# Masks of the last part's scans split between ScalarE and VectorE, in a graph aggregation kernel

### What is the reference?

```python
seg_sum = jax.ops.segment_sum(edge_attr, row, num_segments=N)
seg_max = jax.ops.segment_max(edge_attr, row, num_segments=N)
cnt = jax.ops.segment_sum(jnp.ones((edge_attr.shape[0], 1), edge_attr.dtype), row, num_segments=N)
seg_mean = seg_sum / jnp.maximum(cnt, 1.0)
seg_max = jnp.where(cnt > 0, seg_max, 0.0)
h = jnp.concatenate([seg_sum, seg_max, seg_mean, u[batch]], axis=1)
h = jax.nn.relu(h @ W1 + b1)
return h @ W2 + b2
...
x = _layernorm(x + _L0_gnn_ref(...), axis=-1)
```

### What was edited?

The masks of the last part get buffers of their own, two for each kind (`pQ`), by turns of the pieces. VectorE makes only `keep` of a piece, in `keep_rows`: that of piece 0 ahead of all scans, and that of piece c + 1 between the sums and the maxima of piece c. ScalarE makes `keepm` from it (`part_masks`, by two copies with a scale), and it counts the rows of a partition that belong to its first node: the sign of the difference to that node's number, squared and summed, gives the other rows, and VectorE subtracts their number from all rows at the end. ScalarE does pieces 0 and 1 ahead of its cleaning, and each further one after two groups of it. The load of piece c + 2 also waits for the sign of piece c.

```diff
--- before.py
+++ after.py
@@ -198,6 +198,8 @@
         farid = sb("farid", [P, 2], f32)
         lead = sb("lead", [P, 2], f32)
         lp = sb("lp", [P, 2], f32)
+        others = sb("others", [P, NP2], f32)
+        signs_of = sb("signs_of", [P, max(PARTS)], f32)
         t1 = sb("t1", [P, 8], f32)
         fixi = sb("fixi", [P, 2 * LAST + 1], i32)
         nf = sb("nf", [P, 2 * F], f32)
@@ -255,6 +257,8 @@
         iotak = iotap.bitcast(bf16).rearrange("p (n k) -> p n k", k=K)
         pM = [banks[:, 6, 256:258 + CX], banks[:, 6, 384:386 + CX]]
         assert 2 + CX <= 128
+
+        pQ = [[banks[:, 1 + b, 0:2 + CX] for b in range(2)], [banks[:, 3 + b, 0:2 + CX] for b in range(2)]]
         pO = [banks[:, 1 + b, 0:NT] for b in range(2)]
         pN = banks[:, 7, 0:NT]
         pX = banks[:, 7, :].rearrange("p (k n) -> p k n", k=4)
@@ -303,6 +307,11 @@
         s_mask = sem("s_mask")
         s_sc = sem("s_sc")
         s_so = [sem(f"s_so{b}") for b in range(2)]
+        s_keep = sem("s_keep")
+        s_keepm = sem("s_keepm")
+        s_keep1 = sem("s_keep1")
+        s_sign = sem("s_sign")
+        s_others = sem("s_others")
         s_lid = sem("s_lid")
         s_sh = sem("s_sh")
         s_nf = sem("s_nf")
@@ -455,6 +464,7 @@
             for c in range(NP2):
                 store_part(c)
                 if c + 2 < NP2:
+                    sp.wait_ge(s_sign, c + 1)
                     load_part(c + 2)
             sp.wait_ge(s_init, 16 * (1 + 2 * LAST + 3))
             sp.wait_ge(s_fo, PH)
@@ -778,10 +788,10 @@
                     return nc.vector.memset(row, (0.0, -FLT_MAX)[kind])
                 return nc.vector.tensor_copy(row, sc[:, 1 - b, 0 if d else above, kind * F:(kind + 1) * F])
 
-            def scans(b, kind, features, n, d):
+            def scans(b, kind, features, n, d, masks=pM):
 
                 for f in features:
-                    to, mask, of = sc[:, b, 0:n + 1, kind * F + f], pM[kind][:, d:n + 1 + d], xs[:, b, 0:n + 1, f]
+                    to, mask, of = sc[:, b, 0:n + 1, kind * F + f], masks[kind][:, d:n + 1 + d], xs[:, b, 0:n + 1, f]
                     if d:
                         to, mask, of = to[:, ::-1], mask[:, ::-1], of[:, ::-1]
                     last = nc.vector.tensor_tensor_scan(
@@ -954,27 +964,46 @@
             sort_round(ROUNDS - 1, last=True)
 
 
+            def keep_rows(c):
+
+
+                kg, n = KB[LAST] + c, PARTS[c]
+                b = kg % 2
+                v.wait_ge(s_xs[b], 16 * XS_UP[kg])
+                if c == 0:
+                    pass_opens(b, n, 0)
+                else:
+                    then(nc.vector.tensor_copy(xs[:, b, 0, F:W], xs[:, 1 - b, PARTS[c - 1], F:W]))
+                nc.vector.tensor_tensor(pQ[0][b][:, 1:n + 1], xs[:, b, 1:n + 1, F], xs[:, b, 0:n, F],
+                                        ALU.is_equal).then_inc(s_keep, 1)
+
+            for b in range(2):
+                for kind in range(2):
+                    then(nc.vector.memset(pQ[kind][b][:, 0:1], 0.0))
+            keep_rows(0)
             for c in range(NP2):
                 kg, n = KB[LAST] + c, PARTS[c]
                 b = kg % 2
-                v.wait_ge(s_xs[b], 16 * XS_UP[kg])
-                v.wait_ge(s_sc, kg)
-                if c == 0:
-                    pass_opens(b, n, 0)
-                chunk_masks(kg, b, n, 0, c == NP2 - 1)
-                if c == NP2 - 1:
-                    v.sem_inc(s_lid, 1)
+                masks = [pQ[kind][b] for kind in range(2)]
+                v.wait_ge(s_keep, c + 1)
                 v.wait_ge(s_so[b], 16 * SO_UP[kg - 2])
                 state_row(b, 0, n, 0, c == 0, PARTS[c - 1]).then_inc(s_row, 1)
                 v.wait_ge(s_row, 2 * kg + 1)
-                scans(b, 0, range(F), n, 0).then_inc(s_half, 1)
-                if c == NP2 - 1:
+                v.wait_ge(s_keep1, c + 1)
+                scans(b, 0, range(F), n, 0, masks).then_inc(s_half, 1)
+                if c + 1 < NP2:
+                    keep_rows(c + 1)
+                else:
+                    nc.vector.tensor_copy(farid[:, 0:1], xs[:, b, n, F:W]).then_inc(s_lid, 1)
+                    v.wait_ge(s_others, NP2)
+                    then(nc.vector.reduce_sum(lead[:, 0:1], others[:], axis=AX.X))
+                    then(nc.vector.tensor_scalar(lead[:, 0:1], lead[:, 0:1], -1.0, float(R[LAST]), ALU.mult, ALU.add))
                     crosses(LAST, 0)
                 v.wait_ge(s_half, 2 * kg + 1)
                 state_row(b, 1, n, 0, c == 0, PARTS[c - 1]).then_inc(s_row, 1)
                 v.wait_ge(s_row, 2 * kg + 2)
-                last = scans(b, 1, range(F), n, 0)
-                last.then_inc(s_half, 1)
+                v.wait_ge(s_keepm, c + 1)
+                scans(b, 1, range(F), n, 0, masks).then_inc(s_half, 1)
                 v.wait_ge(s_half, 2 * kg + 2)
                 v.sem_inc(s_sc, 1)
             nc.vector.tensor_copy(tail[:, 0, :], sc[:, (KB[LAST] + NP2 - 1) % 2, PARTS[-1], :]).then_inc(s_nf, 1)
@@ -1359,10 +1388,29 @@
                                bias=hasm[:, p, t:t + 1])
                 last.then_inc(s_clean, 1)
 
-            for q in range(NPAIR // PG):
-                clean(0, q)
-            for q in range(NPAIR // PG):
-                clean(1, q)
+            def part_masks(c):
+
+
+
+                b, n = (KB[LAST] + c) % 2, PARTS[c]
+                keepm, other = pQ[1][b][:, 1:n + 1], signs_of[:, 0:n]
+                a.wait_ge(s_keep, c + 1)
+                act(keepm, pQ[0][b][:, 1:n + 1], ACT.Copy, scale=2.0, bias=-1.0).then_inc(s_keep1, 1)
+                if c:
+                    a.wait_ge(s_others, c)
+                act(other, xs[:, b, 1:n + 1, F], ACT.Sign, scale=-1.0, bias=edgeid[:, 0:1]).then_inc(s_sign, 1)
+                a.wait_ge(s_keep1, c + 1)
+                act(keepm, keepm, ACT.Copy, scale=FLT_MAX).then_inc(s_keepm, 1)
+                a.wait_ge(s_sign, c + 1)
+                act(other, other, ACT.Square, accum_out=others[:, c:c + 1]).then_inc(s_others, 1)
+
+            groups = NPAIR // PG
+            part_masks(0)
+            part_masks(1)
+            for q in range(LAST * groups):
+                clean(q // groups, q % groups)
+                if q % 2 and q // 2 + 2 < NP2:
+                    part_masks(q // 2 + 2)
 
             def copy_h(q, b, n, first=False):
                 a.wait_ge(s_hT, q + 1)
```

### Where does the old version spend its time?

One profiled execution on the slowest core, in us unless ns is written; L12 is line 12 of the kernel. 1 busy time (PEld: TensorE's weight loads), 2 busy tenths in 40 slices (PEclk: granted clock), 3 DMA queues, 4 the chain that ended last, 5 costly groups with the idle time before them and its releaser, 6 DMA issues.

```text
span 2444.8 us, 50274 instructions
## 1 busy us (share of the span) xinstructions
PE 1758.7 (72%) x12453; PEld 1384.5 (57%) x12453; DVE 1540.6 (63%) x7790; ACT 1230.6 (50%) x3975; POOL 1794.3 (73%) x1886
## 2 busy tenths in 40 slices
PE   7887777788777777787777767677786777710187
PEld 6666666666565655666666656565565566510154
DVE  9655554444466666666665457667676667549577
ACT  8554454455444455445545445444454445428722
POOL 0777777777777777777777777777777777777675
PEclk8887777776777688657777767766667656765555
DMA  3111111111315434543443224464555554447522
GB/s 74 24 26 26 26 26 26 26 26 26 89 27 118 94 64 104 117 97 69 96 87 72 42 70 89 107 136 112 131 116 128 119 125 107 94 139 288 181 50 48
DMA packets 584463, 209.37 MB, mean 86 GB/s; under 512 B 541295, under 2 KB 571306, under 8 KB 583098
## 3 DMA queue, kind: packets, MB, share of 16 engines
q1 hardware_dynamic: 524794, 170.62, 29.6%
q0 software_dynamic: 59584, 37.97, 7.3%
HBM read 87.26 MB, written 121.17 MB: 85 GB/s over the span
## 4 chain that ended last, share of the span: by engine, by line
POOL 43%; issue 24%; DMA 10%; PE 9%; DVE 9%; ACT 2%; POOLq 1%; ACTq 0%; DVEq 0%; SPq 0%
POOL sorted_rows L511 39%; DMA sorted_rows<-feat,pos 7%; DVE sc L787 4%; POOL sc L568 4%; DMA feat<-in_edge_attr 3%; PE banks L1133 3%; PE banks L1125 2%; ACT table L1281 2%; DVE sc L616 1%; PE banks L1114 1%; PE banks L1112 1%; PE banks L1104 1%; DVE picked L734 1%; PE banks L1134 1%; POOLq L509 1%
## 5 line engine op out<-in xcount | busy, mean ns | idle before, releaser
L511 POOL DMA_INDIRECT sorted_rows<-feat,pos x1629 | 1565.0, 961 | 497.7 <-issue 464.6
L1133 PE MATMUL banks<-table,work 128*128 128x98 f32 x3328 | 933.1, 373 | 1.3 <-DVE picked L720 1.3
L1125 PE MATMUL banks<-work 128*128 128x98 bf16 x1664 | 445.9, 268 | 461.8 <-ACT table L1281 461.5
L734 DVE SCALAR_TENSOR_TENSOR picked<-banks,work 128x98 f32<-128x98 f32 x1632 | 325.0, 255 | 643.7 <-PE banks L1134 639.1
L1133 PEld LDWEIGHTS banks<-table,work 128*128 128x128 f32 x3328 | 716.8, 266 | 1.6 <-DVE picked L720 1.5
L1125 PEld LDWEIGHTS banks<-work 128*128 128x128 bf16 x1664 | 204.7, 123 | 682.9 <-ACT table L1281 678.6
L1281 ACT ACTIVATE table<-banks 128x98 f32<-128x98 f32 x1664 | 422.9, 254 | 161.1 <-PE banks L1125 149.9
L787 DVE TENSOR_TENSOR_SCAN sc<-banks,xs 128x79 f32<-128x79 f32 (+3 forms) x1920 | 488.7, 327 | 2.1
L1134 PE MATMUL banks<-work,earlier 128*128 128x98 bf16 x1664 | 448.1, 269 | 0.0
L1272 ACT ACTIVATE earlier<-banks 128x512 bf16<-128x512 f32 x416 | 248.4, 597 | 353.2 <-PE banks L1114 350.8
L1268 ACT ACTIVATE loT<-banks 128x512 bf16<-128x512 bf16 x416 | 246.2, 592 | 150.4 <-PE banks L1104 135.4
(11 more groups left out here) (170 smaller groups left out, 1519.6 us busy)
## 6 DMA issues: line engine op xcount, KB each, us to landing
scanned_pairs<-sc SPq DMA_DIRECT2D x96, 416.0 KB
scanned_pairs<-sc SPq DMA_DIRECT2D x64, 448.0 KB
sorted_rows<-feat,pos POOLq DMA_INDIRECT x1661
feat<-in_edge_attr SPq DMA_DIRECT2D x415, 64.0 KB
xs<-sorted_rows SPq DMA_DIRECT2D x32, 643.5 KB, 5.5
scanned_rows<-sc SPq DMA_DIRECT2D x4, 4032.0 KB
xs<-sorted_rows SPq DMA_DIRECT2D x32, 462.0 KB, 5.6
xs<-sorted_rows SPq DMA_DIRECT2D x4, 2079.0 KB, 15.7
```

Source lines behind the costliest of these rows:

```text
L511: g.indirect_dma_start(rows_dram[ph], bass.IndirectOffsetOnAxis(pos[0:parts, j, k:k + 1], 0), feat[0:parts, j, k, :], None).then_inc(s_sca ...
L734: nc.vector.scalar_tensor_tensor(out=picked[:, k, :], in0=pG[:, j % 2, k * NT:(k + 1) * NT], scalar=1.0, in1=oh_hi[:, j, :, k], op0=ALU.mu ...
L1125: mm(C, oh_lo[:, j, :, k], oh_hi[:, j, :, k], start=False, stop=True, skip_group_check=True).then_inc(s_C, 1)
L1133: mm(row, loTf[:, j % 2, k, :], table[:, k % 2, :], start=True, stop=False)
```

### How long did it take before?

| what | before |
|---|---|
| median of 3 runs | 2445.99 us |
| the profiled execution's own time | 2446.67 us |
| its span in the profile | 2444.8 us |
| VectorE busy | 1540.6 us (63%) |
| ScalarE busy | 1230.6 us (50%) |
| GpSimd busy | 1794.3 us (73%) |
| TensorE busy | 1758.7 us (72%) |
| DMA | 209.37 MB, mean 86 GB/s |

### What was expected?

VectorE's scans of the last part were taken to set the end: 25 us of new waits for rows less 4 us saved at the boundaries put it 21 us later, at 2467 us, range 2458 to 2474.

### Did it help?

Slower: a run takes 0.84% more time than it did.

| | time, us (median) | ratio to before |
|---|---|---|
| before | 2445.98 (6 runs) | |
| changed | 2467.27 (6 runs) | 1.0084, 95% interval 1.0071 to 1.0097 |

The changed kernel is 21.3 us slower. The profiled execution took 2464.61 us, with a span of 2462.6 us.

What follows compares the result with a forecast made beforehand.

Steps and rivals of the forecast that it cites:

- the rows are wanted before they can be there: VectorE's last-part scans: next rows wanted 10.4 us after the maxima end; loads issued 0.44 us behind it take 12.3 or 19.2.
- The waits, piece by piece: VectorE behind each piece's sums: waits for rows of 2.3, 9.2, 9.2 and 4.5 us for pieces 2 to 5, 25 us.
- The last term: VectorE's wait for piece 5, whose load is about a third as large: an estimated 4.5 us.
- The saving at the boundaries: Between one piece's maxima and the next sums on VectorE, 1.91 us shrinks by about 0.8 at five boundaries, saving 4 us.
- the moved compare and one-column copy: On VectorE, moved ahead of the maxima: compare 0.39 us and copy 0.15, with their waits 0.75 us in all.
- the state row: VectorE's copy that remains between maxima and the next sums, put at 0.3 us.
- The named way to the other side: Load served ahead of or apart from the store lands within 10.4 us, nothing waits, 4 us saved: 2442 us; faster 0.03.
- The path to the end: GpSimd idles 5.11 us until the last piece's rows are stored, so scan gains or losses pass to the end.
- ScalarE's part: ScalarE's masks fit in its idle time, though the cleaning of the gathered rows behind them slips; no size given.

### Why was the prediction right, and which terms were off?

The prediction was 2467 us, and the kernel took 2467.27 us, 21.3 more than the kernel before. Its mechanism is the measured one. Two of its terms were too small, on opposite sides of the sum, so that the hit to 0.3 us is partly luck.

- **The main cause: the rows are wanted before they can be there.** Making the next piece's compare between sums and maxima moved VectorE's need for the load forward by a whole set of maxima. The prediction said that the rows are needed 10.4 us after the end of the maxima before, and that the load is issued 0.44 us behind that end and lands 12.3 or 19.2 us later. In the changed kernel the loads of pieces 2 to 4 land after 12.16, 19.12 and 19.29 us, and VectorE waits 26.6 us in all. With the compare alone put back behind the maxima the kernel took 2441.78 us, 3.8 less than before. With nothing but such a wait added to the kernel before it took 2464.59 us, 19.0 more.
- **The waits, piece by piece.** Predicted were 2.3, 9.2, 9.2 and 4.5 us for pieces 2 to 5, 25.2 in all. Measured were 2.09, 9.05, 9.22 and 6.11 us, and 0.15 for piece 1. The last term, which the prediction called an estimate, was off by 1.6 us. Scaling 19.2 us by the bytes of store and load together would give 14.9 us, and the small load behind a full store landed after 16.18 us.
- **The saving at the boundaries.** Predicted was 0.8 us at each of five, 4 us. With the load issued ahead of the store, so that no wait hides it, a full piece takes 21.27 us (sums at 2206.70 and again at 2227.97), where it took 22.40 before, 1.1 us less. The stage is 5.0 us shorter, and the time 5.8 us less than that of the kernel before with the same order. The lines of VectorE around one piece, first of the kernel before (its sums run from 2212.45 to 2222.56), then of the one with the load first:

```profile
2222.60 0.18 DVE L779 COPY xs<-sc 128x32 f32<-128x32 f32 x1
2222.82 10.11 DVE L787 TENSOR_TENSOR_SCAN sc<-banks,xs 128x127 f32<-128x127 f32 x32
```

```profile
2206.70 10.11 DVE L798 TENSOR_TENSOR_SCAN sc<-banks,xs 128x127 f32<-128x127 f32 x32
2216.73 0.13 DVE L977 COPY xs<-xs 128x1 f32<-128x1 f32 x1
2216.89 0.39 DVE L978 TENSOR_TENSOR banks<-xs 128x126 f32<-128x126 f32 x1
2217.19 0.17 DVE L790 COPY xs<-sc 128x32 f32<-128x32 f32 x1
2217.39 10.11 DVE L798 TENSOR_TENSOR_SCAN sc<-banks,xs 128x127 f32<-128x127 f32 x32
```

The prediction put the moved compare and one-column copy at 0.75 us, waits included. Between sums and maxima they added only 0.32 us (0.58 instead of 0.26): the copy starts before the last scan has ended, and the state row before the compare has. Between the maxima and the next sums 0.47 us is left (2227.50 to 2227.97), of which the prediction put the state row at 0.3. Too little saving (1.0) and too little waiting (1.4) nearly cancelled.

- **Why the load is late.** The named way to the other side was that the load lands ahead of or apart from the store, with 2442 us. It did not happen: behind the store, the same load landed after 19.12 us. It can be made to happen: with the two issues exchanged, the waits fell from 26.6 to 0.3 us and the time to 2440.19 us. The Trainium skill says in "DMA: Bandwidth & Descriptors", section "Queues, rings and completion order", that on each DMA engine descriptors are consumed in ring order. The two orders agree with it. An even share between store and load would have left the load late in both, by an estimate from these landings some 14 us behind its issue.
- **The path to the end.** The prediction took a delay of the scans as a delay of the end, because GpSimd stood idle 5.11 us before the gather that follows the last store. The profile before named nothing that this idle time waited for; in the changed kernel it names the store, and the idle time is 26.0 us. From the gather to the end pass 146.88 us, as against 147.54 before, 0.7 less, and from the last store's issue to the gather 5.46 us instead of 6.60, 1.1 less. So the delay of the scans passed through, all but 1.8 us. For a gain the path is narrower, a limit that the prediction did not name. With the load first, 0.68 us of GpSimd's idle time was left, so a further gain in the scans would have come to little.
- **ScalarE's part.** The prediction said that it fits into idle time and that the cleaning slips. VectorE waited 0.2 us for a mask. ScalarE, whose program puts the masks between groups of its cleaning, waited 64.8 us for VectorE's late compares, and began its last cleaned tile at 2331.5 us where it had begun it at 2311.5. The 146.88 us show that this cost nothing here. Without the waits for rows it is otherwise: with the compare back behind the maxima (2441.78 us), the cleaning lies on the chain that ended last, and TensorE's first matmuls of the network wait 11.61 us for it, as against 0.99 before. There the slip was no longer free.

The common advice holds only with its timing stated. The Trainium skill has in "Trainium Kernel Development and Optimization", section "Best Practices", that DMA should overlap with compute by double buffering. Both kernels have two buffers and issue the load at the same point of the loop. In the changed one, the overlap had shrunk from two sets of scans to one, 10.1 us against a landing of 19.1.

### What carries over to other kernels?

Before work on the next tile is moved forward to fill a gap, note the time from the issue of that tile's load to the new point of use, and compare it with the load's landing time in the same stretch, not with its size alone. Here a gap of 1.9 us a piece was closed at the price of up to 9.2 us a piece, and either the compare left where it was or the load issued ahead of the store turned a loss of 21.3 us into a gain of 3.8 or 5.4. When store and load leave the same engine at the same moment, the one that somebody waits for goes first.

### What was not expected of the hardware?

A load of 726 KB behind a store of 4032 KB landed after 16.18 us, and one of 2079 KB behind the same store after 19.12 and 19.29 us: the store ahead of it, the larger of the two, weighs more than the load's own size. By the KB the two count nearly alike. Between a small store (1408 KB, 12.16 us) and a full one (19.1 us), with the same load of 2079 KB, lie 7 us for 2624 KB, or 2.7 us for 1,000 KB. The two loads differ by 1353 KB and 3.0 us, 2.2 us for 1,000 KB. These two lines leave offsets of some 2.8 and 5.6 us, and whether they belong to the transfers or to the gathers running beside them stays open.

ScalarE's sign over 126 columns took 508 ns on average, and its square over as many 293 ns, as the groups of the changed kernel show (busy us, mean ns). Over 44 columns they took 364 and 240 ns. So a further column costs the sign 1.76 ns and the square 0.65, and of the 215 ns between them some 140 grow with the columns. The sign reads every 33rd word and takes the number to subtract from a tile, the square reads a dense row; which of these, or the function itself, makes the difference was not tried.

```profile
L1401 ACT ACTIVATE signs_of<-xs,edgeid 128x126 f32<-128x126 f32 x4 | 2.0, 508 | 0.0
...
L1405 ACT ACTIVATE signs_of<-signs_of 128x126 f32<-128x126 f32 x4 | 1.2, 293 | 0.0
...
L1401 ACT ACTIVATE signs_of<-xs,edgeid 128x44 f32<-128x44 f32 x2 | 0.7, 364 | 0.0
...
L1405 ACT ACTIVATE signs_of<-signs_of 128x44 f32<-128x44 f32 x2 | 0.5, 240 | 0.0
```
